# Recurrence kernel: order of GpSimd's pair tables and state decays within a chunk

**Trace summary.** One profiled execution on the slowest core, in us unless ns is written; L12 is line 12 of the kernel. 1 busy time (PEld: TensorE's weight loads), 2 busy tenths in 40 slices (PEclk: granted clock), 3 DMA queues, 4 the chain that ended last, 5 costly groups with the idle time before them and its releaser, 6 DMA issues. The chain is left out here.

```text
span 3025.5 us, 57383 instructions
## 1 busy us (share of the span) xinstructions
PE 2701.4 (89%) x18370; PEld 2279.9 (75%) x18370; DVE 2054.5 (68%) x5896; ACT 1184.1 (39%) x2305; POOL 1434.1 (47%) x1213
## 2 busy tenths in 40 slices
PE   8999999999995788888898888889837986699999
PEld 6888788888885677777777777777736775588887
DVE  4767768768783676777777777777848894633333
ACT  4454454454542222222222222222237784533333
POOL 2545345355364777777777777777622220000000
PEclk9999999999997998999999999999968998899999
DMA  5564565565648444444444444444244543100000
GB/s 122 140 198 134 163 177 147 159 180 135 185 134 266 181 183 153 169 167 169 165 172 165 172 176 182 183 182 181 93 188 175 220 185 121 70 7 10 12 12 14
DMA packets 412562, 442.27 MB, mean 146 GB/s; under 512 B 122304, under 2 KB 367040, under 8 KB 389568
## 3 DMA queue, kind: packets, MB, share of 16 engines
q1 hardware_dynamic: 412352, 439.63, 43.4%
HBM read 308.91 MB, written 131.14 MB: 145 GB/s over the span
## 5 line engine op out<-in xcount | busy, mean ns | idle before, releaser
L355 PE MATMUL pa_ps<-pa_x_hi,pa_w_hi 128*128 128x512 f32 x1296 | 507.5, 392 | 10.4 <-ACT pa_y L298 6.2
L355 PE MATMUL pa_ps<-pa_x_lo,pa_w_hi 128*128 128x512 f32 x1296 | 505.1, 390 | 0.0
L355 PE MATMUL pa_ps<-pa_x_hi,pa_w_lo 128*128 128x512 f32 x1296 | 504.9, 390 | 0.0
L1030 DVE TENSOR_TENSOR pb_tmp<-pb_gb,pb_ps 128x112 f32<-128x112 f32 (+6 forms) x1792 | 328.2, 220 | 98.7 <-POOL pb_gb L721 88.6
L438 DVE SCALAR_TENSOR_TENSOR pa_cv<-pa_y,pa_taps,pa_cv 128x2048 f32<-128x2048 f32 x144 | 354.8, 2464 | 17.8
L1035 DVE TENSOR_TENSOR pb_ps<-pb_ps,pb_tmp 128x112 f32<-128x112 f32 (+6 forms) x1792 | 331.3, 226 | 6.3 <-DVE pb_tmp L1030 3.1
L721 POOL TENSOR_TENSOR pb_gb<-pb_gb,pb_ng 128x448 f32<-128x448 f32 (+6 forms) x448 | 330.9, 778 | 2.3 <-DMA pb_gb<-scratch_pairs 2.3
L904 PEld LDWEIGHTS pb_ps<-pb_Gm,pb_XT 128*128 128x128 f32 x2048 | 248.7, 196 | 68.9 <-issue 38.6
L355 PEld LDWEIGHTS pa_ps<-pa_x_hi,pa_w_hi 128*128 128x128 f32 x1296 | 243.7, 188 | 69.0 <-ACT pa_y L298 11.1
L705 POOL TENSOR_TENSOR pb_UT<-pb_UT,pb_crow 128x1024 f32<-128x1024 f32 x120 | 280.5, 2361 | 11.9 <-DMA pb_crow<-scratch_crow 11.9
L355 PEld LDWEIGHTS pa_ps<-pa_x_hi,pa_w_lo 128*128 128x128 f32 x1296 | 243.7, 188 | 50.9
(11 more groups left out here) (189 smaller groups left out, 5557.1 us busy)
## 6 DMA issues: line engine op xcount, KB each, us to landing
pb_crow<-scratch_crow SPq DMA_DIRECT2D x30, 2048.0 KB, 9.6
pb_gb<-scratch_pairs SPq DMA_DIRECT2D x64, 896.0 KB, 8.4
pa_o_ng<-scratch_beta SPq DMA_DIRECT2D x16, 1024.0 KB, 8.0
scratch_ng<-pa_o_ng SPq DMA_DIRECT2D x16, 1024.0 KB, 4.5
scratch_A<-pa_o_A SPq DMA_DIRECT2D x16, 1024.0 KB, 4.5
scratch_vt<-pa_o_vt SPq DMA_DIRECT2D x16, 1024.0 KB, 4.5
scratch_q<-pa_o_q SPq DMA_DIRECT2D x16, 1024.0 KB, 6.9
scratch_g<-pa_o_g SPq DMA_DIRECT2D x16, 1024.0 KB, 8.0
```

What stands on the lines that cost most here:

```text
L355: last = nc.tensor.matmul(out, w[:, mat, k, :], xx[:, k, b * S:(b + 1) * S], start=(k == 0 and n == 0), stop=(k == KT - 1 and n == 2))
L1030: tt(tmp[:, hs, 0:w], gb[n][:, hs, off[t]:off[t] + w], xs[:, qs, t:t + 1].broadcast_to([P, QUART, w]), ALU.mult).then_inc(s_mul, 1)
```

**Old kernel.**

| what | value |
|---|---|
| median of 3 runs | 3029.47 us (3019.24 to 3034.47) |
| profiled execution: its time, its span | 3027.24 us, 3025.5 us |
| PE busy, share of the span | 2701.4 us, 89% |
| DVE busy | 2054.5 us, 68% |
| POOL busy | 1434.1 us, 47% |
| ACT busy | 1184.1 us, 39% |
| idle of DVE ahead of line 1030, of it put down to POOL's pair tables | 98.7 us, 88.6 us |
| 1500 to 2000 us: POOL's `less_v` waits for DVE's UT, and for DVE's O | 50.0 us in 6 (longest 8.4), 35.4 us in 6 (longest 5.9) |
| 1500 to 2000 us: DVE's line 1030 waits for POOL's pair tables | 25.8 us in 9 (longest 4.1) |
| 1507 to 1584 us: PE, DVE, POOL, ACT busy | 69.21, 59.81, 58.17, 20.54 us of 77 |

**Task.**

```python
def step(St, inp):
    q_t, k_t, v_t, a_t, b_t = inp
    err = jnp.einsum('bhvk,bhk->bhv', St, k_t) - v_t
    St = a_t[..., None] * St - (b_t[..., None] * err)[..., None] * k_t[:, :, None, :]
    o_t = jnp.einsum('bhvk,bhk->bhv', St, q_t)
    return (St, o_t)
S0 = jnp.zeros(...)
_, os_ = lax.scan(step, S0, (qs, ks, vs, as_, bs))
```

**Modification.** At a chunk's beginning GpSimd multiplies the tables of blocks 0 and 1, subtracts v for the first half, does the decays 0 and 1, multiplies the table of block 2, and then subtracts v for the second half. The table of block 3 is multiplied in the first half of block 1. Decay 4 is done in the second half of block 1, decay 5 in the first half of block 2, and decays 6 and 7 where all of 4 to 7 were.

```diff
             def chunk(c, i, p, more):
                 with_gates(c, 0)
+                with_gates(c, 1)
                 less_v(c, D_START + D_CH * c - 6, 0)
                 pool.wait_ge(s_rl[p], 32 * i + 32)
                 if more:
...
                     pool.wait_ge(s_dp, D_START + D_CH * c - 6)
                     decay(0)
                     decay(1)
+                with_gates(c, 2)
                 less_v(c, D_START + D_CH * c, 1)
-                with_gates(c, 1)
                 for n in range(NBL - 1):
                     for hf in range(2):
...
                         if (n, hf) == (1, 0):
-                            with_gates(c, 2)
-                        if (n, hf) == (1, 1):
                             with_gates(c, 3)
+                        if n + hf == 2 and more:
+                            if n == 1:
+                                pool.wait_ge(s_crl, 32 * c + 32)
+                                pool.wait_ge(s_dp, D_START + D_CH * c)
+                            decay(3 + n)
                 if more:
-                    pool.wait_ge(s_crl, 32 * c + 32)
-                    pool.wait_ge(s_dp, D_START + D_CH * c)
-                    for e in range(4, 8):
+                    for e in (6, 7):
                         decay(e)
```

**Predicted.** The prediction took the fixed sequence of ScalarE and TensorE to set the steady pace. Steady chunks 3.3 us, first chunk 4 us and last 3 us sum to about 10 us: 3029.5 to 3019 us, range 3003 to 3031.

**Effect.** The edit hardly moved the run time (-0.31%).

| | before | with the change |
|---|---|---|
| median of 20 runs | 3038.99 us | 3030.24 us |
| lowest to highest | 3019.24 to 3056.22 us | 3016.00 to 3042.82 us |
| ratio, 95% interval | | 0.9969 (0.9954 to 0.9984) |
| profiled execution: time, span | 3027.24, 3025.5 us | 3042.82, 3041.1 us |

What follows compares the result with a forecast made beforehand.

Steps and rivals of the forecast that it cites:

- VectorE's wait for the third table is not the pace: Steady chunks: VectorE's 4.09 us wait for GpSimd disappears, but VectorE then waits for TensorE instead; not the 57 us otherwise possible.
- Short chunks: Steady short chunks of the recurrence: an earlier VectorE wins 0.08 us at X's copy, counted 7 times.
- Long chunks: Neighbouring, longer steady chunks of the recurrence: an earlier VectorE wins 0.39 us each, counted 7 times.
- First and last chunk: Ends of the recurrence: 4 us from VectorE's 11.82 us wait in the first, 3 us from TensorE's 3.77 us in the last.
- The moved decays: GpSimd's decays moved within the chunk: they need the second load of rows and have some 10 us to spare.
- The clock: TensorE's clock over the kernel: the forecast sum of about 10 us gave it no term.
- The starting time: Whole kernel before the change: taken as 3029.5 us, from which about 10 us were subtracted to reach 3019 us.

**Why the prediction was right in its mechanism and wrong in its time.**

In short: the change took away almost all of VectorE's waiting for GpSimd's tables, and it returned only about 9 us, because in the steady chunks the fixed order of ScalarE's copies and TensorE's products sets the pace. The prediction had that right. What failed is the step from the saving to a time: it started from 3029.5 us for the kernel before, where 20 runs gave 3038.99 us, and its sum had no term for TensorE's clock.

**VectorE's wait for the third table is not the pace: right.** The prediction said that 4.09 us of waiting in each steady chunk would vanish and hardly anything come back, because ScalarE copies the solved X out in a fixed place of its sequence with TensorE. This is the main cause of the measured outcome. With the change VectorE's waits for the tables in the steady chunks fell from 61.5 us to none. In one short chunk at full clock 4.5 us of them went, 3.9 us came back as waits for TensorE's cross and state products, and the chunk went from 76.73 to 76.64 us. The chip confirmed it from the other side. With the change and ScalarE's copies of X put ahead of the key and gram copies, a short chunk took 72.36 us and the kernel 2994.3 us. With the same copies first but the tables left where they were, it was 77.39 us and 3067.0 us: there the tables' move is worth 5.0 us per short chunk, a dip of the clock of about 1.4 us included.

**Short chunks: right in kind, half in size.** 0.08 us was forecast for each, taken as the time between the end of the key copies and the start of X's copy; 0.1 to 0.2 us came. Successive copies of ScalarE overlap a little in the trace: with the change X's copy starts 0.44 us after the start of key copies that take 0.55 us, where it was 0.63 us, so it moved by 0.19 us.

**Long chunks: right at equal clock.** 0.39 us was forecast for each. Long chunks without any dip of the clock took 78.80 and 78.86 us before and 78.12, 78.51 and 78.71 us with the change, 0.4 us less in the mean; the copy of X alone gave 0.50 us in the chunk compared in detail (0.94 to 0.44 us behind the start of the key copies). Over all long chunks of the first traces without a stretch of half clock the mean fell by 1.45 us (80.12 to 78.67 us), because the short dip at the loop's return, present in 8 of 10 such chunks of two traces before, was present in 2 of 8 with the change. With only the table of block 1 moved it was in 5 of 5, with all tables but no decay moved in 2 of 5, so it goes with the tables of blocks 2 and 3. Why it is rarer was not tried.

**First and last chunk: about right.** 4 us were forecast for the first; from the first solve to the first steady chunk it was 83.22 to 79.08 us, 4.1 us, and in a second pair of traces 83.57 to 78.14 us, 5.4 us. VectorE's wait of 11.82 us for the second table went and one of 6.88 us for W less v came, as the prediction had said that the second half must still wait for it. With the table of block 1 alone moved it was 78.61 us. 3 us were forecast for the last; TensorE's waits for X there fell from 8.9 to 5.7 us, but its products took 1.4 us longer at a granted clock of 0.85 against 0.89, and 64.83 to 62.97 us is 1.9 us. The chunk ahead of it gave 0.6 us.

**The moved decays: right.** They were said to have time to spare. GpSimd did wait 0.4 to 1.7 us for their rows in block 1 of each steady chunk, but with the tables moved and the decays left in place a short chunk took 76.61 us, the same.

**The clock: a step that failed, a term put at nothing.** The sum of 10 us had no term for TensorE's clock, and the change moved it both ways. Leaving stretches and short dips out, the parts add up to about 10 us, as forecast: 4.1 in the first chunk, 7 x 0.15 and 6 x 0.4 in the steady ones, 0.6 and 1.9 at the end. The rarer short dips give about 1 us more in each long chunk that lost one. Against it stand stretches of about 20 us at a granted clock of 0.50, which cost 7 to 9 us each: in both traces of the change 4 of the 14 steady chunks have one, in both of before it is 1. Had all timed runs differed by these counts, the change would have come out slower, so they can't have.

The granted clocks of the timed runs give the balance, as an estimate. The kernel with only the tables moved had 0.9582 in the mean of 10 runs (mean time 3030.1 us), the kernel before beside it 0.9601 in 19 (3033.7 us). A straight line through those 19 runs gives 2.6 us for each 0.001 of clock, which agrees with the stretches: 20 us at half clock lower the mean clock of the kernel by 0.0033 and cost 7 to 9 us. So the lower clock took about 5 us, and at equal clock that kernel would be about 8 us faster instead of 4. The 20 runs of the whole change had 0.9581 and a mean of 3029.9 us; at that clock the line gives 3038.7 us for the kernel before, 9 us more. How often the stretches come in a run that isn't profiled stays open.

16 of the products from which a chunk starts took 1.89 us at clock 1.00 (2.4 GHz) and 3.51 us at 0.50 (1.2 GHz). The Trainium skill, "TensorE: Matmul & The Clock Gate", section "What's actually happening", has the gate at either half or full rate; the traces agree.

**The starting time: the step that put the total off.** The prediction subtracted its 10 us from 3029.47 us, the median of three runs, and came to 3019 us. The median of before over 20 runs is 3038.99 us, 9.5 us above that start, and this is most of the 11 us by which the measured 3030.24 us lies above the forecast. The rest is the saving itself, 8.75 us measured where 10.5 were forecast. The forecast relative change, 0.9965, is near the measured 0.9969, but that is not a confirmation of the absolute time, which came out just inside the range of 3003 to 3031. The start and the missing term are related: among the 19 further runs of the kernel before, the fastest, 3020.31 us, had a granted clock of 0.966 and the slowest, 3051.86 us, had 0.953. A median of three of such a kernel was too weak a base for a difference of 10 us. That the first three runs had a higher granted clock than most is likely but not shown, as it isn't recorded for them.

**What to carry to other kernels.**

A wait that the profile puts down to a helper is worth removing only if the engine behind the waiter is ready to take the result earlier; look up when the next engine's copy starts and what stands right before it in its own order. Two order changes can be worth little or less than nothing by themselves (0.3% faster; 1.1% slower, most of it by stretches of half clock) and 1.4% together, so a change that frees slack is best tried with the one that uses it. A difference of 10 us in a kernel whose runs spread over almost 40 us needs more than three runs for its start. Where the clock can fall, compare chunks at equal granted clock before adding up.

**What the runs showed of the hardware.**

TensorE's clock fell while it was busy, without a gap ahead of it. Timeline of TensorE before, where the stretch begins; no wait of TensorE is recorded in the 14 us ahead of it:

```profile
1119.70 0.38 PE L846 MATMUL pb_ps<-pb_warm 128*128 128x512 bf16 x1 [0.30 <-DVE pb_UT L1057]
1119.92 1.89 PE L877 MATMUL pb_ps<-pb_kq,pb_UT 128*128 128x64 f32 x16
...
1133.98 0.60 PE L846 MATMUL pb_ps<-pb_warm 128*128 128x512 bf16 x2
1134.41 2.20 PE L904 MATMUL pb_ps<-pb_Gm,pb_XT 128*128 128x32 f32 x16
1136.42 1.04 PE L846 MATMUL pb_ps<-pb_warm 128*128 128x512 bf16 x2
1137.25 3.51 PE L877 MATMUL pb_ps<-pb_kq,pb_UT 128*128 128x64 f32 x16
```

Every such stretch of a steady chunk shows in the distance between the chunk's two `less_v`, which grows from 12.4 to about 20 us. When a short chunk was made 4.3 us shorter by putting ScalarE's copies of X first, the number of chunks with a stretch rose from 4 to 7 of 14; what the two have to do with each other wasn't tried. The short dips, on the other hand, followed a gap of TensorE, of 1.4 to 1.9 us at the loop's return, though not every such gap was followed by one.

GpSimd's tables now run beside VectorE's state updates and start products instead of beside the solve. The Trainium skill, "GPSIMD Engine Reference", section "Specifications", says that the two share their SBUF interfaces and contend in some kinds of VectorE instructions. Each of the VectorE instructions compared here has one input in PSUM, and no contention shows: the state update took 681 ns in the mean before and 682 ns with the change, the solve's product 220 ns in both.
